# Gate and up LoRA products over pairs of sequences, with B gathered in two column parts and the second half tile's tail one chunk later

**Profile.** The page is one execution under the profiler, slowest core; times in us unless marked ns, Lnnn a source line. Parts: engine busy times, 40 slices in busy tenths (PEclk is TensorE's granted clock), DMA queues, the critical chain, the costliest instruction groups (busy, mean ns, idle before and its releaser), DMA issues.

```text
span 999.5 us, 21735 instructions
## 1 busy us (share of the span) xinstructions
PE 936.8 (94%) x8600; PEld 708.5 (71%) x8600; DVE 546.0 (55%) x1227; ACT 291.4 (29%) x513; POOL 244.7 (24%) x480
## 2 busy tenths in 40 slices
PE   2786889999999999999999999999999999999998
PEld 2554765868778686868677786868687786868694
DVE  5877673646556372636455472736465463736443
ACT  3754551313222231223232231213232232313111
POOL 1220025032321414041322414140323214140010
PEclk9999999999999999999999999999999999999999
DMA  9850423021111323131210313030221213131000
GB/s 209 325 169 1 156 69 115 22 93 44 59 56 25 112 25 112 22 109 28 79 43 19 111 25 112 22 114 23 82 54 32 84 25 112 25 111 23 24 11 22
DMA packets 61984, 72.58 MB, mean 73 GB/s; under 512 B 39729, under 2 KB 43002, under 8 KB 61882
## 3 DMA queue, kind: packets, MB, share of 16 engines
q1 hardware_dynamic: 54186, 42.86, 15.1%
q0 software_dynamic: 7168, 28.32, 8.6%
q10 hardware_dynamic: 528, 0.00, 0.0%
HBM read 50.98 MB, written 11.80 MB: 63 GB/s over the span
## 4 chain that ended last, share of the span: by engine, by line
PE 79%; DVE 11%; ACT 4%; issue 3%; DMA 1%; POOL 0%; SPq 0%; ACTq 0%; DVEq 0%; POOLq 0%
PE gu_ps L1313 37%; PE d_ps L1335 23%; PE gu_ps L1325 6%; DVE ob_buf L990 2%; DVE x L994 2%; ACT ob_buf L743 2%; PE o_ps L1369 2%; PE h_ps L1268 2%; PE h_ps L1258 1%; PE d_ps L1340 1%; PE h_ps L1284 1%; DVE x_max L996 1%; DVE sq_own L930 1%; PE o_ps L1370 1%; DVE act L1066 1%
## 5 line engine op out<-in xcount | busy, mean ns | idle before, releaser
L1313 PE MATMUL gu_ps<-xT,w_gu 128*128 128x256 f16 x4224 | 491.4, 273 | 7.9 <-DVE act L1066 7.5
L1313 PEld LDWEIGHTS gu_ps<-xT,w_gu 128*128 128x128 f16 x4224 | 406.5, 98 | 82.7 <-issue 23.1
L1335 PE MATMUL d_ps<-dn,act_t 128*128 128x512 f16 x1056 | 238.4, 379 | 2.0 <-DVE dn L982 2.0
L764 ACT ACTIVATE th<-gu_ps,u_gu 128x256 f32<-128x256 f32 x176 | 81.4, 471 | 411.8 <-PE gu_ps L1325 410.2
L1335 PEld LDWEIGHTS d_ps<-dn,act_t 128*128 128x128 f16 x1056 | 101.5, 98 | 116.3 <-ACT dn L689 2.2
L1063 DVE SCALAR_TENSOR_TENSOR silu<-th,gu_ps 128x256 f32<-128x256 f32 x176 | 73.3, 417 | 189.1 <-ACT th L764 189.1
L1325 PE MATMUL gu_ps<-tT,b_gu 128*128 128x128 f16 x1408 | 107.3, 219 | 2.7 <-DMA b_gu<-b_up_tab,idx 1.8
L1325 PEld LDWEIGHTS gu_ps<-tT,b_gu 128*128 128x128 f16 x1408 | 93.2, 98 | 7.1 <-issue 3.1
L1066 DVE SCALAR_TENSOR_TENSOR act<-gu_ps,u_gu,silu 128x256 f32<-128x256 f32 x176 | 85.2, 484 | 6.2
L1104 DVE SCALAR_TENSOR_TENSOR o_tile<-d_ps,a_exp,x 128x512 f32<-128x512 f32 x32 | 24.0, 751 | 102.3 <-PE d_ps L1340 102.3
L1053 DVE TENSOR_REDUCE a_max<-act 128x1 f32<-128x256 f32 x176 | 73.2, 416 | 3.8
(11 more groups left out here) (196 smaller groups left out, 917.0 us busy)
## 6 DMA issues: line engine op xcount, KB each, us to landing
x<-in_x SPq DMA_DIRECT2D x32, 256.0 KB, 4.3
out<-o_tile SPq DMA_DIRECT2D x32, 256.0 KB, 2.7
b_up_tab<-bg_out SPq DMA_DIRECT2D x8, 352.0 KB, 3.0
wgu_st<-in_L_cond_W_down SPq DMA_DIRECT2D x2, 1376.0 KB, 7.2
wgu_st<-in_L_cond_W_gate SPq DMA_DIRECT2D x1, 2560.0 KB
wgu_st<-in_L_cond_W_up SPq DMA_DIRECT2D x1, 2560.0 KB, 11.9
dn<-in_L_cond_A_down SPq DMA_DIRECT2D x1, 1376.0 KB, 6.2
w_gu<-in_L_cond_B_gate SPq DMA_DIRECT2D x2, 640.0 KB
```

The source lines that it names most:

```text
L764: nc.scalar.activation(th[:, (t.par + c) % 2, :], gu_ps[(t.par + c) % 2][:, 0, :], ACT.Tanh, scale=u_gu[t.par][:, 0:1].bitcast(F32)).then_ ...
L1313: nc.tensor.matmul(bank[:, g, :], w_gu[:, h, i, columns(g)], xT[t.par][:, j, h, :], start=g + h + k == 0, stop=False)
L1335: nc.tensor.matmul(d_ps[s][:, :], act_t[:, i, c, s * P:(s + 1) * P], w_dn[:, c, j, :], start=first and k == 0, stop=False)
```

**Timings so far.**

| what | before |
| --- | --- |
| time, median of 3 runs | 1002.44 us (1002.38 to 1003.44) |
| the profiled execution | 1001.37 us, span 999.5 us |
| TensorE busy | 936.8 us (94%) |
| VectorE, ScalarE, GpSimd busy | 546.0 (55%), 291.4 (29%), 244.7 us (24%) |
| gate/up main matmuls, 128x256, x4224 | 491.4 us busy |
| gate/up LoRA matmuls, 128x128, x1408 | 107.3 us busy |
| down matmuls, 128x512, x1056 | 238.4 us busy |
| B gathers, x32 | 34.0 us of GpSimd, 1061 ns each |
| from issue of a B gather to its landing, min/median/max | 4.8/6.3/8.1 us |
| DMA | 72.58 MB, 73 GB/s over the span |

**Computes.**

```python
def lora_add(base, inp, A, B):            # A, B chosen by lora_indices, one of 16 adapters, rank 16
    Ab = A[layer_idx][lora_indices]
    Bb = B[layer_idx][lora_indices]
    t = jnp.einsum('bri,bni->bnr', Ab, inp)
    return base + jnp.einsum('bor,bnr->bno', Bb, t) * SCALE

# first block: h = gelu(W_sess[session]^T x + b), out = W2^T h + b2, masked by length; x = x + out
gate = lora_add(jnp.einsum('bnh,fh->bnf', x, W_gate), x, A_gate, B_gate)   # F = 1376
up = lora_add(jnp.einsum('bnh,fh->bnf', x, W_up), x, A_up, B_up)
act = silu(gate) * up
down = lora_add(jnp.einsum('bnf,hf->bnh', act, W_down), act, A_down, B_down)
x = x + down
```

**Patch.** The 128 rows of a gate/up LoRA matmul now hold two sequences instead of four, with all four combinations of high and low part of B and of t. So one matmul serves 64 columns (two sequences) and no second one for the low part of t follows: 8 matmuls of 64 columns a chunk instead of 8 of 128. The row order of t is made by one more VectorE operation and a per-partition factor (0 or -1) that takes the high part away on the low rows. B is gathered per pair of sequences (each table row is now read twice), and in two column parts from two tables: chunks 0 to 4, gathered for the next tile once chunk 4 of this one is done, and chunks 5 to 10, gathered at the start of the tile; that is 8 gathers a tile instead of 2. The first block's output of the second half tile, and with it the maximum over x, moves from behind chunk 4 to behind chunk 5 on ScalarE and VectorE. Index tables get two more columns.

```diff
--- before.py
+++ after.py
...
+B_CHUNKS = [5, FC - 5]
+B_WIDTH = [n * P for n in B_CHUNKS]
+PPS = BPS // 2
...
-        b_up_tab = nc.dram_tensor("b_up_tab", (2 * AR, 2 * FP), F16).ap()
+        b_up_tab = [nc.dram_tensor(f"b_up_tab_{k}", (2 * AR, 2 * w), F16).ap() for k, w in enumerate(B_WIDTH)]
...
-        idx_tab = sb("idx_tab", [P, SUBS, 2], I32)
+        idx_tab = sb("idx_tab", [P, SUBS, 2 + PPS], I32)
+        t_is_low = sb("t_is_low", [P, 1], F32)
...
+        b_gu = [None, [[sb(f"b_gu_1{s}{q}", [P, 2, B_WIDTH[1]], F16) for q in range(PPS)] for s in range(SPT)]]
         act_t = sb("act_t", [P, 2, FC, TOK], F16)
-        b_gu = [None, [sb(f"b_gu_1{s}", [P, 2 * FP], F16) for s in range(SPT)]]
...
+        tm = sb("tm", [P, SPT, 2, BPS, PPS * RANK], F32)
+        t_sum = sb("t_sum", [P, SPT, 2, BPS * RANK], F32)
...
+        b_gu[0] = [[sb(f"b_gu_0{s}{q}", [P, 2, B_WIDTH[0]], F16) for q in range(PPS)] for s in range(SPT)]
...
+        t_high = sb("t_high", [P, SPT, 2, P], F16)
+        tT = [sb(f"tT_{p}", [P, SPT, 2, P], F16) for p in range(2)]
...
+        bg_loaded = [sem(f"b_gu_gathered_{k}") for k in range(2)]
...
+            def store_b_up(k, g, h):
+                at, w = g * FP + k * B_WIDTH[0], B_WIDTH[k]
+                table = b_up_tab[k].rearrange("(t h p) n -> p h t n", t=2, p=P)
+                sp.dma_start(table[:, h, :, g * w:(g + 1) * w], bg_out[:, h, :, at:at + w]).then_inc(s_up_out, 16)
...
-                    for t in range(2):
-                        sp.dma_start(b_up_tab[t * AR + h * P:t * AR + (h + 1) * P, g * FP:(g + 1) * FP],
-                                     bg_out[:, h, t, g * FP:(g + 1) * FP]).then_inc(s_up_out, 16)
+                    for k in range(2):
+                        store_b_up(k, g, h)
...
+            for q in range(PPS):
+                nc.gpsimd.iota(pair_sel_i[:, q, :].rearrange("b (d k n) -> b d k n", d=4, n=RANK), [[0, 4], [1, 2], [0, RANK]],
+                               base=2 * q, channel_multiplier=-1).then_inc(s_iota, 1)
...
-            def gather_b_gu(t):
+            def gather_b_gu(t, k):
                 pool.wait_ge(idx_ready, t.n + 1)
 
-                if not isinstance(t.n, int) or t.n > 0:
-                    pool.wait_ge(gu_psum, FC * (t.n - 1))
+                if t.n > 0:
+                    pool.wait_ge(gu_psum, FC * (t.n - 1) + (B_CHUNKS[0] if k == 0 else FC))
                 for s in range(SPT):
-                    gather(b_gu[t.par][s][:, :], b_up_tab, t, s, 1, bg_loaded[t.par])
+                    for q in range(PPS):
+                        gather(b_gu[k][s][q][:, :, :].rearrange("p g n -> p (g n)"), b_up_tab[k], t, s, 2 + q, bg_loaded[k])
...
-            gather_b_gu(first)
+            gather_b_gu(first, 0)
...
+                pool.wait_ge(s_pps, G_AB + 2 * 6)
+                gather_b_gu(t, 1)
...
-                pool.wait_ge(s_pps, G_W)
-                gather_b_gu(n)
+                gather_b_gu(n, 0)
...
+                    gather_b_gu(t, 1)
                     if has_next:
                         masked_weights(t.next())
-                        gather_b_gu(t.next())
                         gather_a_gu(t.next())
                     gather_bd(t)
                     gather_ad(t)
-                    ready_all_reduce(READIED_FIRST + t.n)
+                    readied = READIED_FIRST + 2 * t.n - 1
+                    ready_all_reduce(readied)
                     if has_next:
                         all_x_max(t.next())
+                        gather_b_gu(t.next(), 0)
+                        ready_all_reduce(readied + 1)
                     all_act_max(t)
...
-                nc.scalar.activation(tT[t.par][:, 0, :, :].rearrange("p g (s n) -> p s g n", s=SPT), tT_ps,
+                nc.scalar.activation(t_high[:, :, :, :], tT_ps,
...
-                             FIRST_WITH + 1: [lambda: first_out(n, 0), lambda: first_out(n, 1)],
+                             FIRST_WITH + 1: [lambda: first_out(n, 0)],
+                             FIRST_WITH + 2: [lambda: first_out(n, 1)],
...
+            const(nc.vector.tensor_scalar(part_i[:, 4:5], part_i[:, 0:1], 32, None, ALU.bitwise_and))
             const(nc.vector.tensor_scalar(sel[:, :, :], sel_i[:, :, :], 0.0, None, ALU.is_equal))
+            const(nc.vector.tensor_scalar(pair_sel, pair_sel_i, 0.0, None, ALU.is_equal))
...
-            const(nc.vector.tensor_copy(spread[:, :, :].rearrange("p k q -> p (k q)"), o_ps[:, 0:5 * SUBS]))
-            bias_ps = o_ps[:, 5 * SUBS:5 * SUBS + BATCHES].rearrange("p (n s e k) -> p n s e k", s=SPT, e=2, k=2)
+            const(nc.vector.tensor_copy(ob_buf[:, PPS * P:PPS * P + (5 + PPS) * SUBS], o_ps[:, 0:(5 + PPS) * SUBS]))
+            const(nc.vector.tensor_scalar(t_is_low[:, :], part_f[:, 4:5], -1.0 / 32, None, ALU.mult))
...
-            const(nc.vector.tensor_scalar(idx_f[:, :, 1], spread[:, 4, :], float(RANK), part_f[:, 2:3], ALU.mult, ALU.add))
+            lora_rows = idx_f[:, :, 1:2 + PPS].rearrange("p q k -> p k q")
+            const(nc.vector.tensor_scalar(lora_rows, spread[:, 4:5 + PPS, :], float(RANK), part_f[:, 2:3], ALU.mult, ALU.add))
 
             const(nc.vector.tensor_scalar(part_f[:, 3:4], part_f[:, 3:4], float(AR), None, ALU.mult))
             settle()
-            const(nc.vector.tensor_scalar(idx_f[:, :, 1], idx_f[:, :, 1], part_f[:, 3:4], None, ALU.add))
+            const(nc.vector.tensor_scalar(lora_rows, lora_rows, part_f[:, 3:4], None, ALU.add))
...
+                nc.vector.tensor_tensor(t_sum[:, :, :, :], t_parts[:, :, 0, :, :], t_parts[:, :, 1, :, :], ALU.add
+                                        ).then_inc(tsum_ready, 1)
+                dve.wait_ge(tsum_ready, t.n + 1)
                 for s in range(SPT):
-                    nc.vector.tensor_tensor(tm[:, s, :, :, :], bc(t_parts[:, s, 0, :, :], 2, 2), bc(t_parts[:, s, 1, :, :], 2, 2),
+                    pairs = [t_sum[:, s, :, q * 2 * RANK:(q + 1) * 2 * RANK] for q in range(PPS)]
+                    nc.vector.tensor_tensor(tm[:, s, :, :, :], bc(pairs[0], 2, 4), bc(pairs[1], 2, 4),
                                             ALU.add).then_inc(tm_ready, 1)
 
             def t_lo(t):
                 dve.wait_ge(thi_ready, t.n + 1)
-                at = [tT[t.par][:, k, :, :].rearrange("p g (s n) -> p s g n", s=SPT) for k in range(2)]
-                nc.vector.tensor_tensor(at[1], tT_ps, at[0], ALU.subtract).then_inc(tlo_ready, 1)
+                nc.vector.scalar_tensor_tensor(tT[t.par][:, :, :, :], t_high[:, :, :, :], t_is_low[:, 0:1], tT_ps, ALU.mult, ALU.add
+                                               ).then_inc(tlo_ready, 1)
...
-                    extra = {FIRST_WITH + 1: [lambda: first_out(n, 0), lambda: first_out(n, 1), lambda: x_max_own(n)],
+                    extra = {FIRST_WITH + 1: [lambda: first_out(n, 0)],
+                             FIRST_WITH + 2: [lambda: first_out(n, 1), lambda: x_max_own(n)],
...
-            nc.tensor.matmul(o_ps[:, 5 * SUBS:5 * SUBS + BATCHES], b_sess2[:, :], one_hot[:, :], start=True, stop=True)
+            for q in range(PPS):
+                nc.tensor.matmul(o_ps[:, (5 + q) * SUBS:(6 + q) * SUBS], pair_sel[:, q, :], ids4f[:, 3, :], start=True, stop=True)
+            nc.tensor.matmul(o_ps[:, (5 + PPS) * SUBS:(5 + PPS) * SUBS + BATCHES], b_sess2[:, :], one_hot[:, :], start=True, stop=True)
...
-                    pe.wait_ge(thi_ready, t.n + 1)
                     pe.wait_ge(tlo_ready, t.n + 1)
-                    pe.wait_ge(bg_loaded[t.par], 16 * SPT * (t.pair + 1))
+                    pe.wait_ge(bg_loaded[0], 16 * SPT * PPS * (t.n + 1))
+                if c == B_CHUNKS[0]:
+                    pe.wait_ge(bg_loaded[1], 16 * SPT * PPS * (t.n + 1))
+                k = int(c >= B_CHUNKS[0])
+                at = (c - k * B_CHUNKS[0]) * P
 
                 for g in range(2):
                     for s in range(SPT):
-                        for j in range(2):
-                            mm = nc.tensor.matmul(bank[:, g, s * P:(s + 1) * P], b_gu[t.par][s][:, columns(g)],
-                                                  tT[t.par][:, j, g, s * P:(s + 1) * P], start=False, stop=g + s + j == 3)
+                        for q in range(PPS):
+                            tok = slice(q * 2 * ROWS, (q + 1) * 2 * ROWS)
+                            mm = nc.tensor.matmul(bank[:, g, s * P:(s + 1) * P][:, tok], b_gu[k][s][q][:, g, at:at + P],
+                                                  tT[t.par][:, s, g, tok], start=False, stop=g + s + q == 3)
                 mm.then_inc(gu_psum, 1)
...
```

More of the change, by code:

```diff
@@ L127, in cond_resid_kernel @@
         col_tab = sb("col_tab", [P, SUBS, C_N], F32)
-        idx_tab = sb("idx_tab", [P, SUBS, 2], I32)
+        idx_tab = sb("idx_tab", [P, SUBS, 2 + PPS], I32)
+        t_is_low = sb("t_is_low", [P, 1], F32)
         x1 = [sb(f"x1_{p}", [P, SPT, H], F32) for p in range(2)]
         cols = [sb(f"cols_{p}", [P, SPT, C_N], F32) for p in range(2)]
```

(39 more changed lines are left out.)

**Outcome.** New time over old: 1.0843, so slower.

The changed kernel took 1088.03 us (median of 4, 1085.13 to 1092.6) against 1002.64 us; the ratio is 1.0843, 95% interval 1.0817 to 1.0869. The profiled execution took 1088.02 us, its span is 1086.2 us against 999.5 us.

The account below looks back on a forecast made before the run. TensorE was taken to bound the stage. From 1002.4 us, 25 us over 14 tiles (net 1.8 us each) and 2 us in the last were taken off and 4 us added for the start: 979 us, range 965 to 997.

Parts of the forecast that it names:

- the strongest way to slower: Next tile's four B gathers run beside x's DMA transposes; held up 4 us, each tile loses about 0.6 us: 1014 us; slower 0.09.
- about 1.7 us of slack: DMA transposes of x, beside the next tile's B gathers: said to have about 1.7 us to spare.
- a hold-up of 4 us: DMA transposes of x: delay by the four B gathers assumed in the slower case, which came to 1014 us.
- 2.58 us as the time of the transposes: DMA transposes of x: said to take 2.58 us alone.
- the end of a 0.5 us wait a tile: Before chunk 7: moving the second half tile's output one chunk later frees act of chunk 5 sooner, ending about 0.5 us.
- The LoRA group of 64 column matmuls: TensorE, each chunk: about 0.24 us instead of 0.45, 0.21 us less; 2.3 us a tile over 11 chunks.
- The feared 43 ns: Slower case: weight loads hold a 64 column matmul at the pair's mean of 43 ns, instead of about 29 ns.
- The new wait for act before chunk 9: TensorE reaches chunk 9 about 1.9 us earlier, but act of chunk 7 ends as before: about 1 us a tile lost.
- The longer start: Start, waiting for the first B gather: four issues of about 1 us instead of two, and longer constant work, cost about 4 us.

**Why the prediction was wrong.**

The change was forecast to make the kernel faster, 979 us in a range of 965 to 997 us; it made it slower, 1088.03 us.

**The main cause** is that GpSimd issues four gathers of B (1.31 MB) right behind the maximum of x, so that they run beside the two DMA transposes of x (0.52 MB). The transposes landed 6.1 us after their issue in the median (over all 32, four of the start included) and up to 11.8 us, against a median of 2.7 us and at most 4.7 us in the kernel before, and TensorE waited 86.3 us for them. With only those gathers held until the transposes had landed, the kernel took 989.5 us and the wait was 1.9 us. With the kernel before and nothing but its own gathers moved to that place, the time rose from 1002.6 to 1042.2 us. With the four gathers in place but of rows of 512 instead of 2560 bytes, so with a fifth of their bytes, it was 981.2 us and the wait 8.9 us. With the four gathers issued far enough ahead of the transposes, it was 993.2 us and the wait 1.9 us.

**The step that failed** was the place given to this collision. The forecast had named it as the strongest way to slower, said that the transposes had about 1.7 us of slack, and took a hold-up of 4 us; but the sum held nothing for it, and slower was given a chance of 0.09. The hold-up was 3 to 9 us (the second transpose of a tile landed 6 to 11.8 us after its issue, against medians of 2.7 to 3.2 us undisturbed), the wait for it 2.8 to 8.0 us a tile, 6.2 us in the mean. The slack was less too. The forecast read 2.58 us as the time of the transposes, but in that row of the kernel before it is the time of their two issues; the second is issued 1.3 us behind the first and lands 2.7 us later. The 1.7 us hold for the kernel before, whose product starts at 528.80 us when the second has landed at 527.05 us. With the gathers held back, the second landed about 0.5 us ahead of the product in most tiles. The rows of the kernel before could have shown more: a gather of that kernel took a median of 6.3 us from issue to landing with no transposes near, and the diff put four of them, issued over some 5 us, into a stretch where the slack was 1.7 us or less. That is an overlap of several microseconds by the times of issue alone, and should have been a term of the sum and not a rival. Its full size could not be read there, as the two flows together also took more of the DMA engines than apart, 10.4 us instead of 7.1 in one tile. The Trainium skill, "DMA: Bandwidth & Descriptors", section "Issuing engines are not separate DMA queues", says that DMAs of all issuing engines run on the same 16 engines and interleave; the trace agrees, the two queues taking 43.2% and 28.8% of the 16 engines in the same 14.5 us.

**What was left out altogether** is the clock. The forecast carried every wait at its own length. In one tile, TensorE stood for 6.9 us, the granted clock fell to 1.2 GHz, and the next 16 matmuls took 2.74 us instead of 1.32, the 24 after them 3.13 us instead of 2.62 (3.92 us in the tile before). Over all 14 tiles these matmuls took 28.7 us longer, most of the 34.8 us of the span's growth that no wait and no matmul count accounts for; the rest stays open. The clock fell behind other waits as well: with the gathers issued so that the maximum of x came late, TensorE waited 71.0 us for act and nowhere for the transposes, and its mean granted clock was 0.945, against 0.946 here and 0.996 before.

**The two parts of the change acted on each other.** The forecast credited the later tail with the end of a 0.5 us wait a tile. The gathers are released by the maximum of x, the transposes by VectorE's act of chunk 6 as well, so a later tail delayed the gathers and hardly the transposes (7.8 instead of 6.6 us, and 10.1 against 10.2 us, from the start of chunk 5 in one tile of each), and took lead from the gathers, 2.3 instead of 3.6 us. With the tail alone put back the changed kernel took 1023.0 us and waited 34.6 us for the transposes. With the gathers held back, so with no collision, the late tail was the better one, 989.5 against 996.2 us (one run).

**The steps that held.** The LoRA group of 64 column matmuls was put at 0.24 us by a pair of another product, and adds 0.23 us, 29 ns a matmul, with its weight loads hidden: 38.7 us less in 176 groups. The feared 43 ns did not come. The Trainium skill, "TensorE: Matmul & The Clock Gate", section "Back-to-back issue gap", has about 60 cycles at 2.4 GHz, 25 ns, for up to 64 columns as an isolated gap, and 134 cycles for 128; the traces have 29 and 56 ns in a stream with weight loads, which agrees with the second and is 4 ns above the first. The same section has about 81 ns for 128 columns in a stream with weight loads; the 56 ns measured here are less, and they decide. The new wait for act before chunk 9 was put at 1 us a tile; one tile has 0.64 us, and all waits for act grew by 2.7 us in sum, where the forecast had 7 us (1 us less 0.5 us in 14 tiles). The longer start was put at 4 us; the first gather landed 1.8 us later. With the gathers held back the kernel took 989.5 us, with 17.6 us of new waits for the late B gathers and 1.9 us for the transposes in it. Less these two it would be about 970 us, an estimate, so the other terms together were some 9 us too slow. No kernel here showed such a time.

**What to carry to other kernels.**

Draw every DMA that a change moves, by time of issue and of landing, against the DMAs that a critical engine waits for, and put their overlap into the sum; spare room in the average (DMA was at 73 GB/s here) says nothing on it. Ask what releases each of the two flows, since a reordering elsewhere can push one into the other, as the tail did here. And count a wait of TensorE of several microseconds at more than its length when the rows show the granted clock falling behind it.

**What the hardware showed that was not expected.**

Gathers and transposes together took more of the DMA engines than apart, but not wherever they met. Apart, in one tile of the kernel with the gathers held back, the transposes took 51.8% of the 16 engines in 5.3 us and the gathers 51.1% in 8.5 us, 2.7 and 4.3 us of all engines, 7.1 us in sum. Together, in one tile of the changed kernel and for the same packets and bytes, they took 28.8% and 43.2% of 14.5 us, 4.2 and 6.3 us, 10.4 us in sum. The rate was not low throughout: with both flows in the engines it was 261 GB/s from 561 to 563 us, and 108 GB/s from 565 to 567 us, when TensorE stood. Apart, the gathers had reached 284 GB/s in 2 us and the transposes 162 GB/s in 2.5 us. With the tail put back, the flows also ran together, but in the tile at 532 us they took 38.7% and 24.3% of 12 us, 7.6 us in sum, hardly more than apart, and the second transpose landed after 5.3 us, about 2 us late. So being together is not enough for the excess. With rows of 512 bytes the transposes landed after 4.0 us (median). What makes the engines slow in the later part of the changed kernel's tile was not taken apart.
